# A local-attention transformer kernel with its unit of work re-ordered: values last, q ahead of k, weights in six transfers

### Which function is being tuned?

```python
def attn_layer(x, Wqkv, qs, ksc, Wo):          # 16 heads of 64, windows of 32 tokens
    q, k, v = heads(jnp.split(x @ Wqkv, 3, -1))
    q = l2norm(q) * qs                          # then rotary embedding
    k = l2norm(k) * ksc
    out = local_attention(q, k, v)              # each window sees itself and the one before
    return out @ Wo

def ffn_layer(x, g, bln, W1, b1, W2, b2):
    xn = (x - mu) / jnp.sqrt(var + 1e-05) * g + bln
    a, gate = jnp.split(xn @ W1 + b1, 2, -1)
    return a * jax.nn.gelu(gate, approximate=False) @ W2 + b2

for i in range(6):
    x = attn_layer(shift_tokens(x), ...) + x
    x = ffn_layer(shift_tokens(x), ...) + x
```

### Which lines change?

Seven things are moved. On PE, `values` moves from ahead of `row_work` to the end of the unit (but for unit 5 of a row, where it keeps its place), and the mask's matmul moves from behind the scores to ahead of them. q is projected in the even and k in the odd steps instead of the other way round (`K, Q = 1, 0`). A layer's Wqkv comes in six transfers of 256 KB in units 2 to 7 of the layer's second row, instead of one in unit 0, and W1 is loaded in unit 1 instead of 0. On ACT, `heads_out` and `values_out` of the unit before open the unit, in this order, where they closed it in the opposite order; GELU's table is loaded in unit 5 behind the inverse norms (`rnorm`) instead of in unit 6 right ahead of GELU. The layer norm's gain and bias (`xh`) go from DVE to POOL, and DVE does `normed_row` ahead of `result`.

```diff
@@ -45,9 +45,11 @@
 L_QA, L_QB, L_KA, L_KB, L_G, L_B, L_B1A, L_B1G, L_B2 = 0, 1, 2, 3, 4, 5, 6, 9, 12
 NLP = 13
-K, Q = 0, 1
+K, Q = 1, 0
 KQ, V = 0, 1
 PRE = 3
+
+QKV_CUTS = 6
 
 NORMED = [(0, 0), (0, 1), (0, 2), (1, 0), (0, 3), (1, 1), (1, 2), (1, 3)] + [(i, c) for i in (2, PRE) for c in range(B)]
@@ -255,7 +257,7 @@
         p = group("kq_mm n2_mm v_mm s_mm t_mm pv_mm y_mm fmean_mm fvar_mm fg_mm fa_mm fy_mm "
                   "sq_first sq_act log_act rn_act v_out exp_act pt_out o_out xs_hi_act fsq_act fln_act frs_act gelu_act "
-                  "max_dve sub_dve sum_dve rec_dve rot_second rot_dve scale_dve resid_dve fxc_dve fmul_dve xh_dve hh_dve fres_dve "
+                  "max_dve sub_dve sum_dve rec_dve rot_second rot_dve scale_dve resid_dve fxc_dve fmul_dve xh_pool hh_dve fres_dve "
                   "split_hi split sqadd rotadd norm_pool xs_lo_pool")
         wqkv_in, wo_in, w1_in, w2_in, lp_in = sem("wqkv_in"), sem("wo_in"), sem("w1_in"), sem("w2_in"), sem("lp_in")
@@ -287,8 +289,9 @@
             sp.dma_start(rot_s, rot).then_inc(z["rot_in"], 16)
 
-            def load_qkv(layer):
-                sp.dma_start(wraw, wqkv[layer, :, :]).then_inc(wqkv_in, 16)
+            def load_qkv(layer, cut):
+                cols = slice(cut * (3 * INNER // QKV_CUTS), (cut + 1) * (3 * INNER // QKV_CUTS))
+                sp.dma_start(wraw[:, cols], wqkv[layer, :, cols]).then_inc(wqkv_in, 16)
 
             def load_out(layer):
@@ -339,13 +342,13 @@
             def load_weights(n, u):
                 layer, b = n // B, n % B
-                if b == 1 and u == 0 and layer + 1 < DEPTH:
+                if b == 1 and 8 - QKV_CUTS <= u and layer + 1 < DEPTH:
                     need(sp, p["split"], piece(layer, 3, V))
-                    load_qkv(layer + 1)
+                    load_qkv(layer + 1, u - 8 + QKV_CUTS)
                 if b == 0 and u == 2 and 0 < layer < DEPTH:
                     need(sp, p["y_mm"], n)
                     load_out(layer)
-                if b == 1 and u == 0 and 0 < layer < DEPTH:
+                if b == 1 and u == 1 and 0 < layer < DEPTH:
                     need(sp, p["fa_mm"], 3 * (n - 1))
                     load_w1(layer)
@@ -353,7 +356,8 @@
 
             sp.dma_start(lp, lparams.rearrange("l p c -> p l c")).then_inc(lp_in, 16)
-            load_qkv(0)
+            for cut in range(QKV_CUTS):
+                load_qkv(0, cut)
             load_out(0)
             load_w1(0)
@@ -478,7 +482,7 @@
                 pi, kind = i // 2, i % 2
                 n, g = pi // GROUPS, pi % GROUPS
-                if kind == K:
+                if kind == Q:
                     need(pe, p["split"], piece(n // B, g, KQ))
                     need(pe, p["xs_lo_pool"], n + 1)
@@ -511,20 +515,21 @@
                 pi, hf = un // 2, un % 2
                 need(pe, p["sub_dve"], un)
+                first = un % UNITS % 2 == 0
+                pe.matmul(bank[5][:, :], identb[:, :], maskb[:, 0:512] if first else maskb[:, 512:1024],
+                          start=True, stop=False)
                 if hf == 0:
+                    need(pe, q_in, 128 * (pi + 1))
                     need(pe, k_in, 64 * (pi + 1))
-                    need(pe, q_in, 128 * (pi + 1))
-                first = un % UNITS % 2 == 0
                 for wl in range(UW):
                     t0 = (hf * UW + wl) * WIN
                     at_ = 64 * slot(wl)
                     for hd in range(GH):
-                        pe.matmul(bank[5][WIN * hd:WIN * hd + WIN, at_:at_ + 64],
-                                  qbd[:, pi % 2, hd // 2, hd % 2, t0:t0 + WIN],
-                                  kb[:, pi % 2, hd // 2, t0:t0 + 2 * WIN],
-                                  start=(wl == 0), stop=False)
-                pe.matmul(bank[5][:, :], identb[:, :], maskb[:, 0:512] if first else maskb[:, 512:1024],
-                          start=False, stop=True).then_inc(p["s_mm"], 1)
+                        mm = pe.matmul(bank[5][WIN * hd:WIN * hd + WIN, at_:at_ + 64],
+                                       qbd[:, pi % 2, hd // 2, hd % 2, t0:t0 + WIN],
+                                       kb[:, pi % 2, hd // 2, t0:t0 + 2 * WIN],
+                                       start=False, stop=(wl == UW - 1))
+                mm.then_inc(p["s_mm"], 1)
 
             def turn(un):
@@ -577,7 +582,7 @@
                 if j == 0:
                     need(pe, w1_in, 16 * (m // B + 1))
-                    need(pe, p["xh_dve"], m + 1)
+                    need(pe, p["xh_pool"], m + 1)
                     need(pe, p["fres_dve"], m)
                 if j == 1:
@@ -638,8 +643,9 @@
                 if 0 <= i - 1 < 2 * NG:
                     norms(i - 1)
-                if 0 <= pi + 1 < NG:
-                    values(pi + 1, un % 2, min(max(n - (u < 6), 0), ROWS))
+
+                if u == 5 and 0 <= pi + 1 < NG:
+                    values(pi + 1, un % 2, min(max(n - 1, 0), ROWS))
                 row_work(n, u)
                 if 0 <= un - 1 < NU:
@@ -647,6 +653,8 @@
                 if u == 5 and 0 <= n - 1 < ROWS:
                     gate(n - 1, 2)
+                if u != 5 and 0 <= pi + 1 < NG:
+                    values(pi + 1, un % 2, min(max(n - (u < 6), 0), ROWS))
 
 
@@ -920,13 +928,11 @@
 
             def gelu(m):
-                act.preload_act_table_set("gelu_and_others")
                 for j, (f0, fn) in enumerate(FT):
                     need(act, p["fg_mm"], 3 * m + j + 1)
...
                     act.activation(gg[0:fn, j, :], bank[(7, 3, 4)[j]][0:fn, :], ACT.Gelu,
                                    bias=lp[0:fn, m // B, L_B1G + j:L_B1G + j + 1]).then_inc(p["gelu_act"], 1)
-                act.preload_act_table_set("natural_log_exp_and_others")
 
             def row_work(n, u):
@@ -938,9 +944,14 @@
                 if u == 6:
                     gelu(m)
+                    act.preload_act_table_set("natural_log_exp_and_others")
 
             for un in range(FIRST, LAST):
                 n, u, i, pi = un // UNITS, un % UNITS, un + 4, un // 2
+                if 0 <= un - 2 < NU:
+                    heads_out(un - 2)
+                if u != 6 and 0 <= (un - 1) // 2 + 1 < NG:
+                    values_out((un - 1) // 2 + 1, (un - 1) % 2)
                 row_work(n, u)
                 if 0 <= un - 1 < NU:
@@ -950,12 +961,13 @@
                 if 0 <= i - 1 < 2 * NG:
                     rnorm(i - 1)
+                if u == 5 and 0 <= pi + 1 < NG:
+                    values_out(pi + 1, un % 2)
+                if u == 5 and 0 <= n - 1 < ROWS:
+
+                    act.preload_act_table_set("gelu_and_others")
                 if 0 <= i < 2 * NG:
                     square_second(i)
-                if 0 <= pi + 1 < NG:
-                    values_out(pi + 1, un % 2)
-                if 0 <= un - 1 < NU:
-                    heads_out(un - 1)
                 if u == 1 and 0 <= n + 1 < ROWS:
                     tokens(n + 1)
@@ -1243,6 +1255,7 @@
                 need(dve, xf_in, 32 * (m + 1))
                 need(dve, p["fmean_mm"], m + 1)
+                need(dve, p["xh_pool"], m)
                 dve.tensor_tensor(fxc, xf, bank[7][:, :], ALU.subtract).then_inc(p["fxc_dve"], 1)
 
@@ -1251,13 +1264,8 @@
 
             def normed_row(m):
-                layer = m // B
                 need(dve, p["frs_act"], m + 1)
                 dve.tensor_tensor(fxc, fxc, frs, ALU.mult).then_inc(p["fmul_dve"], 1)
-                need(dve, p["fmul_dve"], m + 1)
-                need(dve, p["fa_mm"], 3 * m)
-                dve.tensor_scalar(xh, fxc, lp[:, layer, L_G:L_G + 1], lp[:, layer, L_B:L_B + 1], ALU.mult, ALU.add) \
-                   .then_inc(p["xh_dve"], 1)
 
             def result(m):
@@ -1276,14 +1284,14 @@
             def row_work(n, u):
                 m = n - 1
+                if u == 4 and 0 <= m < ROWS:
+                    normed_row(m)
                 if u == 4 and 0 <= m - 1 < ROWS:
                     result(m - 1)
...
                 if u == 1:
                     residual(m)
-                if u == 4:
-                    normed_row(m)
                 if u == 6:
                     gated(m, 0)
@@ -1452,9 +1460,16 @@
                     .then_inc(p["norm_pool"], 1)
 
+            def gained_row(m):
+                layer = m // B
+                need(pool, p["fmul_dve"], m + 1)
+                need(pool, p["fa_mm"], 3 * m)
+                pool.tensor_scalar(xh, fxc, lp[:, layer, L_G:L_G + 1], lp[:, layer, L_B:L_B + 1], ALU.mult, ALU.add) \
+                    .then_inc(p["xh_pool"], 1)
+
             def split_weights(layer, g, part):
 
-                need(pool, wqkv_in, 16 * (layer + 1))
+                need(pool, wqkv_in, 16 * QKV_CUTS * (layer + 1))
                 last = GROUPS * (B * layer - 1) + g
                 if layer and part == V:
@@ -1545,6 +1560,8 @@
                     square_sum(i)
                     rotate(i)
```

(3 more changed lines are left out.)

### Where does the old version spend its time?

How to read it: one execution, slowest core, us unless ns; L and a number is a source line. 1 busy time by engine, 2 the same in 40 slices (tenths; PEclk the granted TensorE clock), 3 DMA queues, 4 the chain that set the end, 5 groups by cost and what they waited for, 6 DMA issues and landing times.

```text
span 2057.2 us, 59103 instructions
## 1 busy us (share of the span) xinstructions
PE 1838.6 (89%) x23984; PEld 1238.7 (60%) x24176; DVE 1598.7 (78%) x2353; ACT 1344.9 (65%) x2323; POOL 1235.1 (60%) x1085
## 2 busy tenths in 40 slices
PE   6176889999899999999999999989999999789997
PEld 2034666666666666666666666666666666426774
DVE  3745878888788887888878888878888888348997
ACT  4344777777677776777667767776777767464444
POOL 1764656775556865658755677556776665103764
PEclk9679999999999999999999999999999999999999
DMA  4002454444544445443453444444444444110000
GB/s 126 0 0 55 111 134 104 104 102 109 137 107 99 101 121 135 108 107 97 119 141 95 99 108 107 128 113 107 108 108 111 108 109 100 46 48 0 1 1 21
DMA packets 110937, 187.12 MB, mean 91 GB/s; under 512 B 25678, under 2 KB 43724, under 8 KB 109772
## 3 DMA queue, kind: packets, MB, share of 16 engines
q1 hardware_dynamic: 110668, 183.32, 35.7%
HBM read 21.76 MB, written 1.05 MB: 11 GB/s over the span
## 4 chain that ended last, share of the span: by engine, by line
PE 39%; DVE 19%; ACT 18%; issue 10%; POOL 9%; DMA 3%; SPq 2%; DVEq 0%; ACTq 0%; POOLq 0%
DVE arena L1206 7%; PE bank L562 6%; DVE arena L1225 4%; PE bank L551 4%; POOL arena L1446 3%; POOL arena L1447 3%; PE bank L495 3%; PE bank L522 2%; PE bank L730 2%; PE bank L720 2%; PE bank L534 2%; ACT arena L903 2%; ACT arena L884 2%; DMA arena<-xres 2%; PE bank L470 2%
## 5 line engine op out<-in xcount | busy, mean ns | idle before, releaser
L1206 DVE SCALAR_TENSOR_TENSOR arena<-bank,arena 128x512 f32<-128x512 f32 x768 | 539.3, 744 | 111.2 <-POOL arena L1447 60.4
L1451 POOL TENSOR_TENSOR arena<-arena 128x512 f32<-128x512 f32 x192 | 200.6, 1045 | 501.9 <-DVE arena L1241 501.9
L903 ACT ACTIVATE arena<-bank 64x512 f32<-64x512 f32 x384 | 227.4, 592 | 124.1 <-PE bank L534 121.3
L1446 POOL TENSOR_TENSOR arena<-arena 128x512 f32<-128x512 f32 x192 | 247.2, 1287 | 51.7 <-DVE arena L1206 39.2
L551 PEld LDWEIGHTS bank<-arena 128*64 128x64 f32 x6144 | 194.7, 138 | 128.0 <-issue 122.1
L1447 POOL TENSOR_TENSOR arena<-arena 128x512 f32<-128x512 f32 x192 | 256.2, 1334 | 0.0
L1436 POOL TENSOR_TENSOR arena<-arena 128x512 f32<-128x512 f32 x192 | 245.7, 1280 | 10.4 <-ACT arena L879 10.4
L1225 DVE SCALAR_TENSOR_TENSOR arena<-bank,arena 128x1024 f32<-128x1024 f32 x192 | 232.1, 1209 | 16.5 <-ACT bank L886 11.8
L522 PE MATMUL bank<-arena 128*32 128x64 f32 x12288 | 215.2, 223 | 11.3 <-DMA arena<-arena 11.3
L551 PE MATMUL bank<-arena 128*64 128x64 f32 x6144 | 221.2, 225 | 1.1 <-ACT arena L903 1.1
L522 PEld LDWEIGHTS bank<-arena 128*32 128x32 f32 x12288 | 184.5, 111 | 60.9 <-issue 52.1
(11 more groups left out here) (243 smaller groups left out, 3746.9 us busy)
## 6 DMA issues: line engine op xcount, KB each, us to landing
arena<-arena SPq DMA_DIRECT2D x384, 128.0 KB
arena<-arena SPq DMA_DIRECT2D x768, 64.0 KB, 2.0
arena<-arena SPq DMA_DIRECT2D x96, 384.0 KB, 3.6
arena<-in_wqkv SPq DMA_DIRECT2D x6, 1536.0 KB, 8.2
arena<-arena SPq DMA_DIRECT2D x96, 96.0 KB, 3.5
arena<-in_wo SPq DMA_DIRECT2D x6, 512.0 KB, 4.9
xraw<-xres SPq DMA_DIRECT2D x24, 128.0 KB, 3.2
arena<-xres SPq DMA_DIRECT2D x24, 128.0 KB, 2.6
```

The source lines that it names most:

```text
L903: ins = act.activation(pts[rows, :, k, :], bank[6][rows, :].rearrange("p (j c) -> p j c", j=4), ACT.Copy)
L1206: return dve.scalar_tensor_tensor(t4[:, o, :], bank[a][:, :], lp[:, i // 2 // GROUPS // B, gain:gain + 1], rot_s[:, at_ + t, :], ALU.mult, ...
L1446: pool.tensor_tensor(dst[:, 0, :], t4[:, 0, :], t4[:, 1, :], ALU.subtract)
L1451: pool.tensor_tensor(probs[:, un % 2], probs[:, un % 2], rc[:, un % 2, :, None].to_broadcast([128, UW, 2 * WIN]), ALU.mult) \
```

### How fast was the old version?

| what | value |
|---|---|
| time before, median of 3 | 2061.99 us (2055.36 to 2062.19) |
| the profiled execution's own time / its span | 2059.06 us / 2057.2 us |
| PE busy | 1838.6 us, 89% |
| DVE busy | 1598.7 us, 78% |
| ACT busy | 1344.9 us, 65% |
| POOL busy | 1235.1 us, 60% |
| 0 to 205 us of the span, ahead of the units: PE busy | 115.45 us of 205 |
| 335 to 1000 us, units alone: PE / DVE / ACT / POOL busy | 628.98 / 546.84 / 480.48 / 447.43 us of 665 |
| 1000 to 1066 us, about one row: PE / DVE / ACT / POOL busy | 62.26 / 54.63 / 47.84 / 39.97 us of 66 |
| 1775 to 2057 us, behind the units: PE busy | 247.84 us of 282 |
| granted PE clock, 335 to 1000 us | 0.99 of full speed |
| one load of an ACT table | 1.28 us |
| transfer of one layer's Wqkv | 1536 KB, 8.2 us from issue to landing |

### What was predicted before the run?

PE was taken to set the pace, busy about 94%, so only its waits could be gained: 24.7 + 16.3 + 6.1 + 3.5 = 50.6 us, less 12 us for added work. 2062 - 51 + 12 = 2023 us, range 2001 to 2045 us.

### Faster or slower?

The edit cost 0.9% of the run time.

The changed kernel takes 2078.62 us (median of 5 runs, 2072.61 to 2083.16) against 2058.54 us before (5 runs, 2055.36 to 2062.19). The ratio is 1.009 with an interval of 1.0064 to 1.0116: it is slower by 0.9%, where a gain of 1.9% was forecast.

The account below looks back on a forecast made before the run.

Parts of the forecast that it names:

- The row mean waits 16.3 us; the large weight transfer now comes behind it: PE's row mean waits 16.3 us for the shifted row in five places; with the weight transfer behind it, this goes.
- The scores wait 6.1 us for q; eight transfers first and four last: PE's scores wait 6.1 us for q's placement; with q's eight transfers first and k's four last, this goes.
- PE is busy 94% of the time on matmuls that the change leaves as they are.: In the stretch of the units PE sets the pace, so the change can bring only what PE waits for.
- With the heads copied first, and the values' product and the scores in between, the transposes' wait of 24.7 us should vanish.: PE's transposes wait 24.7 us for ACT's copy out of bank 6; the new order should remove it.
- 12 us back for the table load ahead of the square, and for the gain on POOL.: Added work delays POOL's rotation and the gate; about 12 us taken back, half a microsecond for each of 24 rows.
- The way to the slower side, DVE's rotation as the new pace.: DVE's rotation paces units without row work, takes back 51 us; 24 rows cost 1 us more: about 2085 us; slower 0.04.

### Why was the prediction wrong?

The forecast was 2023 us from four waits of PE that should vanish (24.7 us of the transposes for ACT, 16.3 us of the row mean for its transfer, 6.1 us of the scores for q, 3.5 us of the gate for the values' copy: 50.6 us) less 12 us for added work on ACT and POOL. Measured were 2078.6 us against 2058.5 us before.

The main cause of the slowdown is that q's eight transfers now stand in SP's queue ahead of the shifted row that PE's mean needs, with PE coming to that mean earlier. With k ahead of q again and nothing else undone the kernel took 2026.1 us, 52.5 us less. PE's wait at the mean went from 44.0 us in 22 rows to 1.0 us. The waits had also brought 11 stretches of lower granted clock, about 17 us by the start times, and without them none came. With q still ahead, and only the row's two transfers put in front of q's eight, the kernel took 2048.1 us, 30.6 us less; there q itself came late.

The second cause is PE's own order. With the values' product and the mask's matmul also put back, the kernel took 1997.8 us, 28.4 us less again. So the account is: 2059 us, less 61 us for the four other parts of the change, plus 28 us for the order on PE, plus 52 us for the swap, which makes 2078 us. The shares hold for edits undone in this order. With the values' product alone put back in the changed kernel, and q still ahead of k, the gain was 42.0 us, as that also hides some of the wait at the mean.

Point by point:

- *"The row mean waits 16.3 us; the large weight transfer now comes behind it", so this goes.* This is the step that failed. The transfer's part was right: the waits of the five rows with a weight load went, as the kernel with the swap, the mask and the values' product put back, but the weights still in pieces, has no wait at the mean at all. It was even priced too low, as the low clock behind those waits had cost another 8 us. But the forecast read only what had ended the wait before, and not what the swap puts ahead of the same transfer. In unit 1 of a row the step is an even one, and with the swap an even step places q, in eight transfers (6.18 us of issue) instead of k's four (about 2.5 us). The second of the row's transfers went out 4.46 us behind the residual, before 1.52 us, while PE's product ahead of the mean (`attend`) ended 5.13 us behind it, before 5.58 us. 16.3 us became 44.0 us.
- *"The scores wait 6.1 us for q; eight transfers first and four last" cures it.* It did, and with the swap alone in the kernel before that wait vanished too; but the time stayed at 2057.8 us, ratio 1.0004, as unit 2 of a row lost what units 3 and 4 gained. There the swap also kept the row's transfers clear of the weight load (16.3 us of wait in five rows became 6.0 us), which the change does by other means. The swap was worth nothing by itself and 52.5 us of loss in company. The sum took the wait as a gain without the wait that the same edit makes.
- *"PE is busy 94% of the time on matmuls that the change leaves as they are."* The matmuls are the same, but their time is not: a unit without waits went from 8.40 to 8.67 us. Values or mask between `attend` and the scores break up two narrow products that followed each other without a gap. With both back in their old places, and k ahead of q in both kernels compared, the time fell from 2026.1 to 1997.8 us, by 28 us. The forecast had no term for it. That the width of the products is the reason was not tried by itself.
- *"With the heads copied first, and the values' product and the scores in between, the transposes' wait of 24.7 us should vanish."* It vanished, but it was only about 15 us long: the rest was the mask's matmul, which the trace of before does not record and which still has to run. The sum of 50.6 us was so some 10 us too high in this term. And the first reason was enough. With values put back ahead of the row work and ACT's new order kept, the transposes waited 0.2 us in all, and the kernel took 2036.6 us, 42 us less than with the move. The move of values bought nothing on that wait, cost 0.20 us a unit, and took away 0.6 us of cover ahead of the mean.
- *"12 us back for the table load ahead of the square, and for the gain on POOL."* No such cost shows. Projection's wait for DVE's rotation fell from 11.0 to 0.6 us instead of growing, and the four other parts together (ACT's order of copies, the early table load, the weights in pieces, gain and bias on POOL) brought 61 us, more than the 50.6 us counted for all. Units 5 and 7 of a row shrank from 9.06 and 9.46 us to 8.67 and 8.45 us. That DVE, which gave up the gain and bias, is ready earlier for it is likely and not shown: which of the four parts brought what was not tried.
- *The way to the slower side, DVE's rotation as the new pace.* It gave 2085 us, near the measured time, but that is luck, as the reason was wrong: PE waited for DVE 0.6 us in all.

### What carries over to other kernels?

When an edit changes which work an issuing queue does in which step, list what stands behind it in that queue in each step, and not only who was waiting for the work that moved: here eight transfers in place of four in front of one small transfer cost 52 us. Price an edit in the kernel that the other edits leave, and not in the one before: the same swap of q and k moved nothing there and cost 52 us here, where the weight load no longer stood in the way and PE came to the mean earlier. Before a wait is counted as a gain, look whether an instruction without a record stands in it: here about 10 of 24.7 us were a matmul. On a PE that is nearly full, keep narrow products next to each other, as a matmul of full width between them cost 0.16 to 0.27 us each time.

### What did the runs show of the hardware?

- The time of a matmul depends on its neighbours: the same mask matmul took 0.22 us ahead of full-width transposes and 0.33 us ahead of 32-column scores.
- Behind waits of 1.85 to 3.13 us the granted clock fell in 11 of 22 rows: 0.55 in the mean over a stretch in which PE was busy all the time, with the six passes of values at up to 2.07 us instead of 1.12 us. In the other 11 rows, with waits of 1.44 to 2.90 us, it did not fall.
- SP issued a small transfer each 0.6 to 0.8 us. Eight of 64 KB took 6.18 us to issue and four of 128 KB took 2.53 us, so that the number of transfers set the delay, and not their bytes.
- A wait that grew from 16.3 us in 5 rows to 30.4 us in 22 rows, and the time did not move (ratio 1.0004, 0.9987 to 1.002): later waits shrank, and with shorter single waits the granted clock fell in two places instead of five.
